# Out projections, layer norm and first up products interleaved with the last slots of two attentions

### What does this kernel compute?

```python
# layer 1                                      # layer 2
x = x + (ctx @ Wo + bo)                        x1 = x + (ctx @ Wo + bo)
h = _ln(x) * g2 + beta2                        h2 = layernorm(x1, gamma2, beta2)
ff = _gelu2(h @ W1 + b1) @ W2 + b2             ff = gelu(h2 @ W1 + b1) @ W2 + b2
return x + ff                                  x2 = x1 + ff; return x + g * (x2 - x)
```

### What does the change do?

The streams of TensorE, ScalarE and VectorE get another order around the end of both attentions. The turned context tiles 0 and 1 come earlier, and out projection 1 as well. VectorE takes the reciprocal deviation and the mean of groups 0 to 7 and the norm of group 0 ahead of the last element's context, and the residual of groups 2 and 3 behind the norms. TensorE turns normed group 0, then context group 3, then makes the first up product, and only then the rest. Buffers are moved so that this can be: the normed tile cS and the scaled tile hT (which was cT) lie in the buffer of the attention bias, as does one half of gT; the first two turned norms and the up products of group 0 use PSUM banks 4 and 5.

```diff
--- before.py
+++ after.py
@@ -211,9 +211,10 @@
         pT = work(4096, 2, HU, S)
         cs = work(6144, 2, 2 * S)
 
-        cS = work(0, 2, GB, D)
         cT = work(1024, 2, GW)
-        gT = work(2048, 2, NF, GW)
+        cS = within(bias_flat, 4096, 2, GB, D)
+        hT = within(bias_flat, 5120, 2, GW)
+        gT = (within(bias_flat, 6144, NF, GW), work(2048, NF, GW))
         yS = work(6144, 2, GB, D)
         zS = work(7168, 2, GB, D)
         pl = work(8192, 2, 16)
@@ -697,23 +698,21 @@
 
                 transposes(NU - 3)
                 pv(NU - 4)
-                back(B - 3)
                 pe.wait_ge(a_add, 2 * NU * (l + 1))
                 turn_context(l, 0)
+                turn_context(l, 1)
+                back(B - 3)
                 transposes(NU - 2)
-                turn_context(l, 1)
+                out_projection(l, 0)
                 pv(NU - 3)
-                out_projection(l, 0)
+                out_projection(l, 1)
                 transposes(NU - 1)
+                turn_context(l, 2)
                 pv(NU - 2)
-                turn_context(l, 2)
                 back(B - 2)
-                out_projection(l, 1)
+                out_projection(l, 2)
                 pv(NU - 1)
-                out_projection(l, 2)
                 back(B - 1)
-                turn_context(l, 3)
-                out_projection(l, 3)
 
             def turn_context(l, g):
                 pe.wait_ge(a_ctx, B * l + GB * (g + 1))
@@ -736,23 +735,33 @@
                 def turn(g):
                     n = NG * l + g + 1
                     pe.wait_ge(m_n, n)
-                    if g >= 2:
-                        pe.wait_ge(m_hT, n - 2)
+                    if g < 2:
+                        bank = 4 + g
+                        pe.wait_ge(a_pT, NU * (l + 1))
+                    else:
+                        bank = g - 2
+                        pe.wait_ge(o_cT, n)
                     if l and g == 3:
                         pe.wait_ge(rm_dve, 5)
                     for j in range(GB):
-                        ins = tr(P[:, g % 2, D * j:D * j + D], cS[:, g % 2, j, :], ident)
+                        ins = tr(P[:, bank, D * j:D * j + D], cS[:, g % 2, j, :], ident)
                     ins.then_inc(m_T, 1)
 
-                def up(g):
+                def up(g, f):
                     n = NG * l + g + 1
-                    pe.wait_ge(m_hT, n)
-                    for f in range(NF):
-                        if g:
+                    bank = 2 + f
+                    if g == 0:
+                        bank = 4 + f % 2
+                        pe.wait_ge(m_hT, NG * l + 1 + f % 2)
+                        if f >= 2:
+                            pe.wait_ge(m_g, NF * NG * l + f - 1)
+                    else:
+                        pe.wait_ge(m_hT, n)
+                        if g == 1 and f < 2:
+                            pe.wait_ge(o_res, NG * l + 3 + f)
+                        else:
                             pe.wait_ge(m_g, NF * (n - 2) + f + 1)
-                        elif f < 2:
-                            pe.wait_ge(o_res, NG * l + 3 + f)
-                        mm(P[:, 2 + f, :], W1[:, l, 128 * f:128 * f + 128], cT[:, g % 2, :], start=True, stop=True).then_inc(m_f, 1)
+                    mm(P[:, bank, :], W1[:, l, 128 * f:128 * f + 128], hT[:, g % 2, :], start=True, stop=True).then_inc(m_f, 1)
 
                 def down(g, between=None):
 
@@ -762,21 +771,26 @@
                         pe.wait_ge(m_t, n - 2)
                     for j in range(GB):
                         for f in range(NF):
-                            ins = mm(P[:, 6 + g % 2, D * j:D * j + D], gT[:, g % 2, f, D * j:D * j + D], W2[:, l, f, :],
+                            ins = mm(P[:, 6 + g % 2, D * j:D * j + D], gT[g % 2][:, f, D * j:D * j + D], W2[:, l, f, :],
                                      start=(f == 0), stop=(f == NF - 1))
                         if between and j < GB - 1:
                             between(j)
                     ins.then_inc(m_y, 1)
 
                 turn(0)
+                turn_context(l, 3)
+                up(0, 0)
                 turn(1)
+                out_projection(l, 3)
                 if l:
                     response_matrix(0)
-                up(0)
+                for f in range(1, NF):
+                    up(0, f)
                 if l:
                     response_matrix(1)
                 for g in range(1, NG):
-                    up(g)
+                    for f in range(NF):
+                        up(g, f)
                     if l and g == 2:
                         response_matrix(4)
 
@@ -836,7 +850,7 @@
                     elif k == 3:
                         ins = tr(P[0:R, 7, 256:384], BBm, ident)
                     else:
-                        pe.wait_ge(m_hT, NG + 2)
+                        pe.wait_ge(o_cT, 2 * NG)
                         ins = mm(P[:, 1, 384:512], BBTt[:, :], RWT[:, :], start=True, stop=True)
                 ins.then_inc(rm_pe, 1)
 
@@ -1043,19 +1056,28 @@
                     act.wait_ge(m_T, n)
                     if g >= 2:
                         act.wait_ge(m_f, NF * (n - 2))
-                    af(cT[:, g % 2, :], P[:, g % 2, :], ACT.Identity, bias=COL[:, bi:bi + 1], scale=COL[:, sc:sc + 1]).then_inc(m_hT, 1)
+                    bank = (4, 5, 0, 1)[g]
+                    af(hT[:, g % 2, :], P[:, bank, :], ACT.Identity, bias=COL[:, bi:bi + 1], scale=COL[:, sc:sc + 1]).then_inc(m_hT, 1)
+
+                def gelu(g, f):
+                    n = NG * l + g + 1
+                    act.wait_ge(m_f, NF * (n - 1) + f + 1)
+                    if g >= 2 and f == 0:
+                        act.wait_ge(m_y, n - 2)
+                    bank = 2 + f if g else 4 + f % 2
+                    af(gT[g % 2][:, f, :], P[:, bank, :], ACT.Gelu if l else ACT.Gelu_apprx_sigmoid,
+                       bias=COL[:, b1 + f:b1 + f + 1]).then_inc(m_g, 1)
 
                 evac(0)
+                out_projection(l, 3)
+                gelu(0, 0)
                 evac(1)
-                for g in range(NG):
-                    n = NG * l + g + 1
+                for f in range(1, NF):
+                    gelu(0, f)
+                for g in range(1, NG):
                     for f in range(NF):
-                        act.wait_ge(m_f, NF * (n - 1) + f + 1)
-                        if g >= 2 and f == 0:
-                            act.wait_ge(m_y, n - 2)
-                        af(gT[:, g % 2, f, :], P[:, 2 + f, :], ACT.Gelu if l else ACT.Gelu_apprx_sigmoid,
-                           bias=COL[:, b1 + f:b1 + f + 1]).then_inc(m_g, 1)
-                    if 0 < g < NG - 1:
+                        gelu(g, f)
+                    if g < NG - 1:
                         evac(g + 1)
 
             for l in range(2):
@@ -1332,19 +1354,19 @@
                 x1 = V if l else X
                 row_sums(B - 3)
                 context(B - 3)
+                out_projection(l, 0)
                 copy_ctx(B - 2)
-                out_projection(l, 0)
+                out_projection(l, 1)
+                rstd(2 * l + 2, 0, by_act=True)
                 row_sums(B - 2)
                 context(B - 2)
-                out_projection(l, 1)
+                mean_of(3 + 2 * l, 0)
                 copy_ctx(B - 1)
-                rstd(2 * l + 2, 0, by_act=True)
-                out_projection(l, 2)
+                normed(cS, x1, 0, m_n)
                 row_sums(B - 1)
                 context(B - 1)
-                mean_of(3 + 2 * l, 0)
-                normed(cS, x1, 0, m_n)
                 normed(cS, x1, 1, m_n)
+                out_projection(l, 2)
                 out_projection(l, 3)
 
             def out_projection(l, g):
```

### What did one profiled run look like?

One profiled execution on the slowest core, in us unless ns is written; L12 is line 12 of the kernel. 1 busy time (PEld: TensorE's weight loads), 2 busy tenths in 40 slices (PEclk: granted clock), 3 DMA queues, 4 the chain that ended last, 5 costly groups with the idle time before them and its releaser, 6 DMA issues.

```text
span 342.5 us, 8964 instructions
## 1 busy us (share of the span) xinstructions
PE 305.9 (89%) x3047; PEld 216.9 (63%) x3047; DVE 237.6 (69%) x1488; ACT 233.4 (68%) x451; POOL 185.8 (54%) x235
## 2 busy tenths in 40 slices
PE   2999698899999998969999968999999987899992
PEld 1876365566667666855777545666676666667782
DVE  5498864778788785584176667888898857852274
ACT  4924548788898888427444487989989993554722
POOL 7770018898888988022000098999988950541000
PEclk9999999999999999969999999999999999899997
DMA  8368998999989500000000200000000000000012
GB/s 205 75 184 196 237 230 189 232 235 235 237 196 202 127 2 3 2 0 2 0 0 18 84 26 2 2 4 2 1 2 3 3 2 1 2 0 0 2 46 77
DMA packets 51016, 26.24 MB, mean 77 GB/s; under 512 B 5478, under 2 KB 50204, under 8 KB 50972
## 3 DMA queue, kind: packets, MB, share of 16 engines
q1 hardware_dynamic: 50156, 25.09, 33.7%
q10 hardware_dynamic: 816, 0.59, 0.6%
HBM read 20.95 MB, written 1.05 MB: 64 GB/s over the span
## 4 chain that ended last, share of the span: by engine, by line
PE 69%; DVE 12%; POOL 9%; ACT 5%; issue 2%; DMA 2%; SPq 1%; DVEq 0%
PE P L644 13%; PE P L619 8%; PE P L755 8%; PE P L765 8%; PE P L669 7%; POOL WORK L416 7%; DVE WORK L1300 4%; PE P L632 3%; PE P L732 2%; PE P L547 2%; DVE WORK L1182 2%; DVE ST L1116 2%; PE P L615 2%; PE P L654 2%; DMA V<-in_itok_B 2%
## 5 line engine op out<-in xcount | busy, mean ns | idle before, releaser
L416 POOL TENSOR_TENSOR WORK<-WORK,MX 128x1024 f32<-128x1024 f32 x64 | 120.1, 1899 | 77.7 <-DVE MX L1300 77.7
L1004 ACT ACTIVATE WORK<-P 128x1024 f32<-128x1024 f32 x64 | 65.0, 1015 | 14.9 <-PE P L644 14.9
L644 PEld LDWEIGHTS P<-CST,WORK 128*128 128x128 f32 x512 | 55.3, 141 | 29.6 <-issue 26.1
L644 PE MATMUL P<-CST,WORK 128*128 128x128 f32 x512 | 68.1, 276 | 6.6 <-ACT WORK L1004 2.7
L1300 DVE CUSTOM_DVE_ANT_0 WORK<-P,FS 128x128 f32<-128x128 f32 x256 | 56.5, 286 | 17.9 <-PE P L619 15.1
L997 ACT ACTIVATE WORK<-WORK 128x1024 f32<-128x1024 f32 x64 | 67.1, 1049 | 0.8 <-POOL WORK L416 0.8
L1300 DVE CUSTOM_DVE_ANT_0 WORK<-P,CST 128x128 f32<-128x128 f32 x256 | 56.5, 286 | 14.5 <-PE P L619 14.5
L669 PE MATMUL P<-WORK,VP 128*32 128x128 f32 x1024 | 41.4, 279 | 1.7 <-DVE gcm L1283 1.6
L1300 DVE DVE_READ_ACCUMULATOR2_ANT MX<- 128x1 f32 x512 | 42.6, 83 | 0.0
L619 PE MATMUL P<-KM,QF 32*128 32x512 f32 x256 | 36.5, 640 | 1.4 <-DVE MX L1300 1.3
L669 PEld LDWEIGHTS P<-WORK,VP 128*32 128x32 f32 x1024 | 24.1, 109 | 12.7 <-issue 12.5
(11 more groups left out here) (176 smaller groups left out, 501.0 us busy)
## 6 DMA issues: line engine op xcount, KB each, us to landing
FS<-in_fside_Bx16xSxS SPq DMA_DIRECT2D x64, 256.0 KB, 5.5
WORK<-in_x SPq DMA_DIRECT2D x4, 256.0 KB, 5.9
W<-in_L_cond_W SPq DMA_DIRECT2D x4, 256.0 KB, 3.2
KM<-WORK SPq DMA_DIRECT2D x16, 64.0 KB, 4.6
KM<-FS SPq DMA_DIRECT2D x16, 64.0 KB, 1.9
out<-WORK SPq DMA_DIRECT2D x4, 256.0 KB, 2.3
V<-MSK SPq DMA_DIRECT2D x2, 256.0 KB, 5.3
V<-MSK SPq DMA_DIRECT2D x1, 384.0 KB, 5.0
```

The lines of the kernel that those rows point to most:

```text
L416: pool.tensor_tensor(SE[:, c, :, :], SE[:, c, :, :], MX[:, c, :, None].to_broadcast([128, HU, S]), ALU.subtract).then_inc(a_sub, 1)
L644: ins = tr(P[:, 4 + hh // 4, S * (hh % 4):S * (hh % 4) + S], SE[:, v % 4, hh, :], ident)
L1004: af(pT[:, v % 2, :, :].rearrange("p h k -> p (h k)"), P[:, 4:6, :].rearrange("p a k -> p (a k)"), ACT.Copy).then_inc(a_pT, 1)
```

### How fast was the old version?

| | |
|---|---|
| measured | 346.87 us (345.76 to 347.6) |
| profiled execution | 345.0 us, its span 342.5 us |
| busy: PE, DVE, ACT, POOL | 305.9, 237.6, 233.4, 185.8 us |
| mean granted clock of TensorE | 0.979 |

### What happened to the run time?

Faster: a run takes 1.1% less time than it did.

The changed kernel took 342.12 us (median of 4 runs, 341.94 to 342.46), against 346.31 us for the kernel before in the same comparison; the ratio is 0.9891, interval 0.985 to 0.9931. That is 4.2 us or 1.1% less. The forecast was 340.5 us. The profiled execution had a span of 340.1 us, against 342.5 us before.

A forecast was written before the change was run, and what follows sets the result against it. Each attention's tail was taken as bound by a chain jumping between engines, not TensorE's throughput. Gains of 3.7 us (first layer) and 3.2 us (second), less 0.5 us, make about 6.4 us: 340.5 us, range 338.3 to 343.6.

The forecast's parts named there:

- 6.4 us: Whole kernel: the gain of both layers, 3.7 and 3.2 us, less 0.5 us, giving 340.5 us.
- What bounds the tail: End of each attention: a chain that jumps between engines, not TensorE's throughput; TensorE busy 0.26 us from 290 to 292.
- The last context 0.8 us earlier: Second attention's end: VectorE has less ahead of the last context and waits less for TensorE, so it ends 0.8 us earlier.
- 6.2 us of TensorE's work and 0.2 us of waits behind the context, instead of 8.8 us: Behind the second attention's last context: TensorE's remaining work at full clock plus waits, a gain of 2.4 us.
- summed at 2.8: Behind the last context: three up products at full clock, 2.8 us of the 6.2 us of TensorE's work.
- The 8.8 us: Kernel before: from the end of the second attention's last context (291.70) to the first group's up products' end (300.54).
- The clock was named in the forecast as a part of the gain: Behind idle time: granted clock 0.50 from 150 to 152; eight transposes of 1.71 us ran at that level too.
- 0.5 us off for the table load: Behind attention: the 1.28 us load precedes the second group's evacuation; 0.5 us off for it and remaining short idle times.
- The gains of 3.7 and 3.2 us: First layer 3.7 us, as it loses more to the clock; second layer 3.2 us, from 0.8 + 2.4.
- The slower outcome: Early norms delay the last context by 2 us, TensorE waits, clock falls in both layers: about 349 us; chance 0.04.

### Why the forecast of faster was right, and why the gain was 4.2 us and not 6.4 us

**The main cause is the clock.** The ends of the two attentions, measured from the transposes of unit 29 to the first down product, took 25.96 and 25.88 us before and 23.20 and 23.81 us after, 4.83 us less. Three steps add up to it; the second and third are measured with the clock at 1.00 on both sides:

| step | first tail | second tail | sum |
|---|---|---|---|
| clock held (kernel before, dummy matmuls in its idle time) | 1.99 | 1.28 | 3.27 |
| new order inside the attention, with the moved buffers | 0.54 | 0.56 | 1.10 |
| new order behind it: norm turned and first up product ahead | 0.23 | 0.23 | 0.46 |

The first line is the kernel before against itself with fillers (23.97 and 24.60 us), the second that against the changed kernel with the old order behind the attention and fillers (23.43 and 24.04 us), the third that against the changed kernel. About two thirds, 3.27 of 4.83 us, come from TensorE's clock, which fell to 0.50 (1.2 of 2.4 GHz) around idle times of 2.15 and 0.69 us before, and which stays at 1.00 now. Where the clock was low, an out projection took 2.07 us instead of 1.16, and eight transposes 1.92 instead of 1.18. The Trainium skill says, in "TensorE: Matmul & The Clock Gate", What's actually happening, that the throttled state is the default and activity releases it; the trace agrees, with 1.00 as soon as the idle time holds matmuls of no use.

These tails are one execution of each kernel. For the other executions there is only a mean granted clock; its median over all of a kernel's executions was 0.970 in 19 runs of the kernel before, 0.980 in 10 with fillers and 0.982 in 4 of the changed kernel, so the clock was better held there too. In the whole time, the fillers alone gave 2.1 us (0.9 to 3.0 us) of the 4.2, which is half rather than two thirds. The whole times don't confirm the two smaller steps: the second would be 3.3 us by them (344.37 to 341.07 us) and the third a loss of 1.05 us, with the start of the program differing from run to run. Runs of the same mean clock, 0.984 to 0.985, fit the tails better: the spans were 341.2 to 342.8 us in four runs with fillers alone and 340.1 and 340.2 us in two of the changed kernel, where the second and third step give 1.56 us.

**What bounds the tail** was rightly named: a chain that jumps between engines, with TensorE busy 0.26 us of 2 before the last context.

**The last context 0.8 us earlier.** It ended 13.15 us after the tail's start before (291.70) and 12.59 us after (290.88), 0.56 us earlier. The mechanism was right; 0.8 us was 0.24 us too much. This is all that the new order inside the attention gave in that tail.

**6.2 us of TensorE's work and 0.2 us of waits behind the context, instead of 8.8 us.** This is the step that failed most. In the second tail 7.3 us were measured (290.88 to 298.22), so 1.5 us were gained behind the context and not 2.4. The term that was mis-sized most is the 0.2 us of waits: TensorE waited 0.38 us for the first group's evacuated norm ahead of its first up product and 0.37 us for the second group's ahead of the next. The rest is the last three up products, 3.09 us long and summed at 2.8; the fourth of the group takes the bank of the second and could load its weights (297.09) only behind that one's gelu (296.98).

**The comparison with 8.8 us mixed two things.** The 8.8 us held work at half clock. With the clock held, the old order behind the attention takes 7.55 us for the same stretch (291.08 to 298.63, new order inside the attention, fillers in the idle time), and the kernel before with fillers takes 7.56 us (294.22 to 301.78): the clock alone makes 1.3 of the 8.8 us. The new order takes 7.34 us, so the turn and the up product that were moved save 0.2 us and not the 1.4 us that they last: what is put ahead of the last context's turn takes the place of a wait, but a wait for ScalarE comes back behind it. The clock was named in the forecast as a part of the gain; it was most of it. The forecast came within 1.6 us in part because the 8.8 us, taken at half clock, held the clock's share without its being summed. Another 0.6 us is luck: the kernel before took 346.31 us in the comparison and 346.87 us when the forecast was counted from it.

**0.5 us off for the table load.** The load of 1.28 us did stand before the evacuation that an up product waits for. Moved to an idle place, it gave back 0.58 us in each tail, 1.16 us in all. The term was in the sum with less than half its size. The kernel with it moved measured 339.31 us, 2.8 us less than the changed kernel; the tails show 1.16 us of that.

**The gains of 3.7 and 3.2 us** became 2.76 and 2.07. The first layer did gain more, by 0.7 us, and for the reason given: its clock cost 1.99 us against 1.28 us in the one profile of before. Whether it costs the first layer more in other executions isn't shown. The gain reached the end: between the tails all kernels took 117.9 to 118.0 us, behind the second 38.0 to 38.2 us.

**The slower outcome** (VectorE delays the last context, clock still low) did not come. A part of it is real: with the old order behind the attention the remaining idle times of 1.08 and 0.69 us were enough in one of two tails for the clock to fall, which cost 2.4 us (25.84 against 23.43 us). In the two tails of the changed kernel's profile it held.

**What stays open** is why equal idle times brought the clock down in one tail and not in the other, and how often the changed kernel's own idle times do so in other executions: its profile shows one execution, though its four times lie within 0.5 us.

### What carries over to other kernels?

Read the granted clock by stretches of 2 us before a gain from moving work is summed: durations taken behind an idle time may be at half clock, and then the sum credits the order with what the clock gives. A few dummy matmuls in the idle time, into a bank that nobody reads, test this without moving anything, and gave 3.3 of 4.8 us in the tails here, 2.1 of 4.2 us in the whole time. When a new order puts a table function earlier, look at where its table load lands; loaded in idle time it gave another 1.2 us.

### What did the runs show of the hardware beyond that?

The start of the program differs between executions by up to 4.5 us in code that no kernel here changes: the first tail began at 134.69, 137.11, 139.21, 136.86, 137.04 and 135.53 us. Part of it is the clock again. In the kernel before the stretches from 38 to 46 us read:

```profile
38.00:42.00 4.00, 1.53 (x12) 1.29 (x12) 3.40 (x9) 1.50 (x5) 0.00 (x0) 1.00 1.22 222
42.00:46.00 4.00, 3.72 (x12) 1.97 (x13) 1.84 (x3) 2.32 (x6) 0.00 (x0) 1.00 1.23 237
```

The same stretches of the kernel before with the fillers, which act only 100 us later:

```profile
38.00:42.00 4.00, 2.29 (x13) 1.87 (x14) 2.59 (x6) 2.08 (x7) 0.00 (x0) 0.74 1.19 216
42.00:46.00 4.00, 4.00 (x9) 1.85 (x8) 0.75 (x1) 1.50 (x4) 0.00 (x0) 0.50 1.23 214
```

And those of the changed kernel:

```profile
38.00:42.00 4.00, 3.03 (x13) 2.35 (x14) 2.03 (x4) 2.33 (x7) 0.00 (x0) 0.61 1.18 211
42.00:46.00 4.00, 4.00 (x9) 1.98 (x8) 0.86 (x2) 1.26 (x3) 0.00 (x0) 0.54 1.24 218
```

All had an idle time of 2.1 us ahead of or at the start of these stretches; the profile of before kept 1.00, the other five fell to 0.50 to 0.56 from 42 to 46 us. The code up to there is the same in all six, and the mean granted clock differs between runs of one kernel as well (0.986 in two and 0.995 in two of the four runs with the old order behind the attention and fillers), so this part of a difference is no gain or loss of a kernel. The kernel before took 344.35 to 348.10 us in 18 of its 19 runs, a spread nearly as large as the effect of the change, which is why the tails in the traces carry the argument; the code between the tails, which no kernel changes, took 117.9 to 118.0 us in all six. The Trainium skill says, in "TensorE: Matmul & The Clock Gate", What's actually happening, that the point at which the clock rises varies from run to run; the rows here show it of the fall, which came in five of six profiles.

The Trainium skill gives, in "ScalarE: Activation LUTs", What ACT_TABLE_LOAD costs, 1283 ns for a table load and a further drain that makes about 2.66 us. The trace agrees on the 1.28 us and shows no drain: in the changed kernel the copy ahead of the load ended at 292.41 and the load began at 292.43, it ended at 293.71 and gelu began at 293.72.
